# The end of a SchNet layer rewritten as one pipeline over node blocks

## What was changed

The separate programs become one. The 25 blocks are cut into seven batches (six of four blocks, one of one). Transposes, copies, both products, soft plus, residual sum and the statistics of the layer norm are issued batch by batch, with PSUM banks and SBUF buffers in pairs. All square roots follow the last batch, then the scaling of each batch and its store. The next layer's weights load at the start of the program; those of the fourth layer load when VectorE has cleared their place, ahead of the seven stores. The soft plus is written as max(z, 0) + ln(0.5 exp(-|z|) + 0.5), with no Relu on ScalarE.

```diff
+                V.memset(acc[:, :, D:X1], 1.0)
                 dve.wait_ge(done, REAL + 1)
-                take_sums(acc, narrow=True)
-        def steps(v, ask):
-            v[V.memset(acc[:, :, D:X1], 1.0)]
-        on_vector(steps)
...
-        dense([acc], [Wc], z[:, :, 0:D])
...
-        on_vector(steps, [lambda: nc.scalar.activation(w, zz, ACT.Relu), lambda: nc.scalar.activation(zz, zz, ACT.Abs),
-                          lambda: nc.scalar.activation(zz, zz, ACT.Exp, scale=-1.0),
-                          lambda: nc.scalar.activation(zz, zz, ACT.Ln, bias=1.0)])
-        y = node[3]
-        dense([u], [Wp], y)
+                take_sums(acc[:, :, 0:D], narrow=True)
...
+        batches = [(i, min(4, KN - i)) for i in range(0, KN, 4)]
+        LAST = len(batches) - 1
...
             @block.sync
...
+                sp.wait_ge(cleared.sem, 1)
+                for dst, src in ((Wlh[0:D, 0:D], a["L3_gnn_W_low"]), (Wlh[D:P, D:2 * D], a["L3_gnn_W_high"]),
+                                 (Wm[:, 2 * D:3 * D], a["L3_gnn_W_mlp"]), (att, a["L3_gnn_att_vec"].partition_broadcast(P))):
+                    sp.dma_start(dst, src).then_inc(later.sem, 16)
+                    later.base += 16
+                for b, (i, nj) in enumerate(batches):
+                    sp.wait_ge(finished.sem, finished0 + b + 1)
+                    sp.dma_start(rows_of(table3)[:, i:i + nj, :], xw[:, i:i + nj, :]).then_inc(stored.sem, 16)
+                    stored.base += 16
...
             @block.tensor
             def _(pe):
+                def turn_sums(b):
...
+                    if b >= 2:
+                        pe.wait_ge(turned_sb.sem, turned_sb0 + b - 1)
+                    for j in range(nj):
+                        last = nc.tensor.transpose(ps[0:X1, b % 2, j * P:(j + 1) * P], acc[:, i + j, :], ident[:, :])
+                    last.then_inc(turned.sem, 1)
+                def first_product(b):
...
+                    pe.wait_ge(turned_sb.sem, turned_sb0 + b + 1)
+                    if b >= 2:
+                        pe.wait_ge(normed.sem, normed0 + b - 1)
+                    for j in range(nj):
+                        last = nc.tensor.matmul(ps[:, 2 + b % 2, j * D:(j + 1) * D], acc_T[0:X1, b % 2, j * P:(j + 1) * P], Wc,
+                                                start=True, stop=True)
+                    last.then_inc(product.sem, 1)
+                def second_product(b):
...
+                    pe.wait_ge(normed.sem, normed0 + b + 1)
...
+                    for j in range(nj):
+                        last = nc.tensor.transpose(ps[0:X1, 4 + b % 2, j * P:(j + 1) * P], u[:, i + j, :], ident[:, :])
+                    last.then_inc(turned2.sem, 1)
+                    pe.wait_ge(turned_sb2.sem, turned_sb20 + b + 1)
...
+                    for j in range(nj):
+                        last = nc.tensor.matmul(ps[:, 6 + b % 2, j * D:(j + 1) * D], u_T[0:X1, b % 2, j * P:(j + 1) * P], Wp,
+                                                start=True, stop=True)
+                    last.then_inc(product2.sem, 1)
+                turn_sums(0)
+                for b in range(len(batches)):
+                    if b < LAST:
+                        turn_sums(b + 1)
+                    first_product(b)
+                    if b:
+                        second_product(b - 1)
+                second_product(LAST)
...
+            @block.scalar
+            def _(act):
+                def copy_sums(b):
...
+                    nc.scalar.copy(acc_T[0:X1, b % 2, 0:nj * P], ps[0:X1, b % 2, 0:nj * P]).then_inc(turned_sb.sem, 1)
+                def softplus_of(b):
...
+                    act.wait_ge(product.sem, product0 + b + 1)
...
+                    nc.scalar.activation(log, ps[:, 2 + b % 2, 0:nj * D], ACT.Abs).then_inc(softplus.sem, 1)
+                    act.wait_ge(softplus.sem, softplus0 + b * 3 + 1)
+                    nc.scalar.activation(log, log, ACT.Exp, scale=-1.0).then_inc(softplus.sem, 1)
+                    act.wait_ge(softplus.sem, softplus0 + b * 3 + 2)
+                    nc.scalar.activation(log, log, ACT.Ln, bias=half, scale=0.5).then_inc(softplus.sem, 1)
+                def copy_hidden(b):
...
+                    act.wait_ge(turned2.sem, turned20 + b + 1)
...
+                    nc.scalar.copy(u_T[0:X1, b % 2, 0:nj * P], ps[0:X1, 4 + b % 2, 0:nj * P]).then_inc(turned_sb2.sem, 1)
+                copy_sums(0)
+                for b in range(len(batches)):
+                    if b < LAST:
+                        copy_sums(b + 1)
+                    softplus_of(b)
+                    if b:
+                        copy_hidden(b - 1)
+                copy_hidden(LAST)
+                for b, (i, nj) in enumerate(batches):
+                    act.wait_ge(to_act.sem, to_act0 + b + 1)
+                    nc.scalar.activation(std[:, i:i + nj], var[:, i:i + nj], ACT.Sqrt).then_inc(from_act.sem, 1)
...
+                def hidden(b):
...
+                    dve.wait_ge(softplus.sem, softplus0 + b * 3 + 3)
+                    V.scalar_tensor_tensor(out=u[:, i:i + nj, 0:D], in0=ps[:, 2 + b % 2, 0:nj * D].rearrange("p (k d) -> p k d", d=D),
+                                           scalar=0.0, in1=logs[:, b % 2, 0:nj * D].rearrange("p (k d) -> p k d", d=D),
+                                           op0=ALU.max, op1=ALU.add).then_inc(normed.sem, 1)
+                def centre(b):
...
+                    V.tensor_tensor(y[:, at, :], xw[:, at, :], ps[:, 6 + b % 2, 0:nj * D].rearrange("p (k d) -> p k d", d=D),
+                                    ALU.add).then_inc(taken.sem, 1)
+                    dve.wait_ge(taken.sem, taken0 + b + 1)
+                    v[V.tensor_reduce(mean[:, at], y[:, at, :], AX, ALU.add)]
...
+                    V.tensor_scalar(var[:, at], var[:, at], 1.0 / D, EPS, ALU.mult, ALU.add).then_inc(to_act.sem, 1)
...
+                for b in range(len(batches)):
+                    hidden(b)
+                    if b:
+                        centre(b - 1)
                 V.memset(state[:, :, D:X1], 1.0)
-                v[V.memset(wbuf[:, 0:6 * D], 0.0)]
+                centre(LAST)
+                V.memset(wbuf[:, 0:6 * D], 0.0).then_inc(cleared.sem, 1)
+                for b, (i, nj) in enumerate(batches):
+                    at = slice(i, i + nj)
+                    dve.wait_ge(from_act.sem, from_act0 + b + 1)
+                    v[V.reciprocal(inv[:, at], std[:, at])]
+                    V.tensor_tensor(xw[:, at, :], y[:, at, :], bc(inv[:, at].unsqueeze(2), nj, D), ALU.mult).then_inc(finished.sem, 1)
...
-        layernorm(y, node[4], xw)
-        with nc.Block() as block:
-            @block.sync
-            def _(sp):
...
-                sp.dma_start(rows_of(table3), xw).then_inc(stored.sem, 16)
...
```

More of the change, by code:

```diff
@@ L114, in build @@
         finished = Signal(sem("nodes_finished"))
+        turned2, turned_sb2 = Signal(sem("second_turned")), Signal(sem("second_turned_sb"))
+        product2, softplus = Signal(sem("second_product")), Signal(sem("softplus_parts"))
+        cleared, later = Signal(sem("weights_cleared")), Signal(sem("later_weights"))
         class Vector:
@@ L1832, in _ @@
                 run_groups(dve, body)
+                V.memset(acc[:, :, D:X1], 1.0)
                 dve.wait_ge(done, REAL + 1)
-                take_sums(acc, narrow=True)
-        def steps(v, ask):
-            v[V.memset(acc[:, :, D:X1], 1.0)]
-        on_vector(steps)
-        z = view(x_all, 0, KN, X1)
-        u = view(x_all, KN * X1, KN, X1)
-        w = view(x_all, 2 * KN * X1, KN, D)
-        dense([acc], [Wc], z[:, :, 0:D])
[L1844 to L1852, removed]
-        on_vector(steps, [lambda: nc.scalar.activation(w, zz, ACT.Relu), lambda: nc.scalar.activation(zz, zz, ACT.Abs),
-                          lambda: nc.scalar.activation(zz, zz, ACT.Exp, scale=-1.0),
-                          lambda: nc.scalar.activation(zz, zz, ACT.Ln, bias=1.0)])
-        y = node[3]
-        dense([u], [Wp], y)
+                take_sums(acc[:, :, 0:D], narrow=True)
         table3, table4, table5 = table("table3", D), table("table4", D), table("table5", D)
@@ L1866, in build @@
         ew = view(score, 0, S, 2)
+        batches = [(i, min(4, KN - i)) for i in range(0, KN, 4)]
+        LAST = len(batches) - 1
+        u = view(x_all, KN * X1, KN, X1)
+        y, squares = node[3], node[4]
+        logs = view(x_all, 8000, 2, 256)
+        acc_T, u_T = view(x_all, 9000, 2, 512), view(x_all, 10100, 2, 512)
+        mean, var, std, inv = (small[:, k * KN:(k + 1) * KN] for k in range(4))
+        half = wbuf[:, 7 * D + 1:7 * D + 2]
+        turned0, turned_sb0, product0, turned20, turned_sb20, product20, normed0, taken0, softplus0, to_act0, from_act0, finished0 = (
+            signal.base for signal in (turned, turned_sb, product, turned2, turned_sb2, product2, normed, taken, softplus, to_act, from_act, finished))
         with nc.Block() as block:
@@ L1880, in _ @@
```

(86 more changed lines are left out.)

## The program it belongs to

```python
def ssp(x):
    return jax.nn.softplus(x) - LOG2
...
h_src = h[src]
w = ssp(edge_feats @ We1.T + be1)
w = ssp(w @ We2.T + be2)
m = h_src * w
agg = jax.ops.segment_sum(m, dst, num_segments=V)
out = ssp(agg @ Wc.T + bc)
return out @ Wp.T + bp
...
x = _layernorm(x + _L0_gnn_ref(...), axis=-1)
x = _layernorm(x + _L1_gnn_ref(...), axis=-1)   # SchNet: the code above
x = _layernorm(x + _L2_gnn_ref(...), axis=-1)   # its gathers read the stored rows of x
x = _layernorm(x + _L3_gnn_ref(...), axis=-1)
```

## Where the time went without the edit

| what | value |
|---|---|
| TensorE matmul busy | 2375.3 us (58%) |
| VectorE busy | 1992.6 us (49%) |
| ScalarE busy | 1778.7 us (44%) |
| GpSimd busy | 2542.6 us (62%) |
| last copy of the edge sums to SBUF begins and ends | 2077.01, 2079.05 us |
| first product, first transpose to last VectorE copy | 2080.03 to 2098.41 us |
| soft plus (L1853 to L1855 on ScalarE, L1852 on VectorE) | 2098.77 to 2109.66 us |
| second product | 2110.19 to 2128.58 us |
| residual sum, next layer's weight loads and their scaling | 2128.85 to 2141.38 us |
| layer norm; each VectorE pass over all 25 blocks takes 1.82 us (L286, L288 to L290, L294) | 2141.86 to 2152.24 us |
| weight loads and table store issued | 2152.70 to 2155.56 us |
| first transpose and first gather of the next layer | 2161.59, 2162.20 us |

### One profiled run, no edit

How to read it: one execution, slowest core, us unless ns; L and a number is a source line. 1 busy time by engine, 2 the same in 40 slices (tenths; PEclk the granted TensorE clock), 3 DMA queues, 4 the chain that set the end, 5 groups by cost and what they waited for, 6 DMA issues and landing times. The chain is left out here.

```text
span 4082.2 us, 49393 instructions
## 1 busy us (share of the span) xinstructions
PE 2375.3 (58%) x11270; PEld 1842.5 (45%) x11270; DVE 1992.6 (49%) x6217; ACT 1778.7 (44%) x4575; POOL 2542.6 (62%) x2653
## 2 busy tenths in 40 slices
PE   4377777211566649888854467775477774333344
PEld 2244444101455627666643355564355553333332
DVE  3488888501355636555525345565345564111115
ACT  1355554122354429988820045560045562334431
POOL 0777773067777427777716777745777754777760
PEclk8677778655555555555555578875568785665656
DMA  2454552132554312222202233432234331111110
GB/s 80 135 145 137 143 139 73 35 98 74 144 147 139 122 42 56 52 52 52 50 9 64 61 110 122 127 110 59 58 108 130 122 114 31 27 27 27 27 23 8
DMA packets 251731, 334.63 MB, mean 82 GB/s; under 512 B 90295, under 2 KB 145465, under 8 KB 251464
## 3 DMA queue, kind: packets, MB, share of 16 engines
q1 hardware_dynamic: 159944, 199.58, 15.2%
q0 software_dynamic: 91520, 131.96, 13.8%
HBM read 278.21 MB, written 53.08 MB: 81 GB/s over the span
## 5 line engine op out<-in xcount | busy, mean ns | idle before, releaser
L569 POOL DMA_INDIRECT x_all<-table,src_i x1760 | 1693.1, 962 | 938.8 <-issue 531.1
L309 POOL DMA_INDIRECT x_all<-table,src_i x880 | 844.5, 960 | 464.1 <-issue 267.5
L726 PE MATMUL ps<-x_all,arena 128*128 128x272 f32 (+1 forms) x1760 | 569.1, 484 | 207.8 <-DVE arena L1005 114.4
L726 PEld LDWEIGHTS ps<-x_all,arena 128*128 128x128 f32 x1760 | 401.6, 290 | 346.4 <-DVE x_all L969 163.3
L781 ACT ACTIVATE work<-x_all,score 128x65 f32<-128x65 f32 x1760 | 430.1, 335 | 236.8 <-PE ps L726 194.6
L347 DVE TENSOR_SCALAR arena<-lane,dsel 128x128 f32<-128x128 f32 x1320 | 281.1, 300 | 450.6 <-PE ps L372 447.5
L726 PE MATMUL ps<-work,arena 128*128 128x130 f32 x1760 | 351.9, 354 | 203.3 <-DVE x_all L1005 171.9
L655 PE MATMUL ps<-arena 128*128 x2640 | 366.6, 267 | 169.7 <-DVE x_all L851 113.0
L726 PEld LDWEIGHTS ps<-work,arena 128*128 128x128 f32 x1760 | 295.8, 242 | 243.5 <-DVE x_all L1005 205.5
L372 PE MATMUL ps<-arena 128*128 128x128 f32 x880 | 203.8, 425 | 346.6 <-ACT arena L409 346.6
L655 PEld LDWEIGHTS ps<-arena 128*128 128x128 bf16 x2640 | 268.8, 102 | 273.7 <-issue 196.4
(11 more groups left out here) (300 smaller groups left out, 3318.8 us busy)
## 6 DMA issues: line engine op xcount, KB each, us to landing
arena<-onehots SPq DMA_DIRECT2D x110, 512.0 KB
x_all<-table,src_i POOLq DMA_INDIRECT x2640
arena<-dst_in_block SPq DMA_DIRECT2D x110, 256.0 KB, 3.6
onehots<-arena SPq DMA_DIRECT2D x55, 512.0 KB, 2.7
arena<-onehots_turned SPq DMA_DIRECT2D x110, 256.0 KB
onehots_turned<-arena SPq DMA_DIRECT2D x55, 256.0 KB, 3.3
arena<-ea_in SPq DMA_DIRECT2D x440, 32.0 KB
score<-flags SPq DMA_DIRECT2D x104, 32.0 KB
```

Source lines behind the costliest of these rows:

```text
L309: pool.indirect_dma_start(out=xa[:, n, 0:D], out_offset=None, in_=table, in_offset=bass.IndirectOffsetOnAxis(ap=src_i[:, n:n + 1], axis=0) ...
L569: pool.indirect_dma_start(out=xr[:, n % (held * G), 0:width], out_offset=None, in_=table, in_offset=bass.IndirectOffsetOnAxis(ap=src_i[:, ...
L726: nc.tensor.matmul(ps[:, STEP_BANK + n % BANKS, 0:W], oh[:, s % 2, j * P:(j + 1) * P], row, start=True, stop=True).then_inc(done, 1)
```

## Measured

Change in run time: -0.34%.

After the change the kernel takes 4067.61 us, the median of seven runs (4064.75 to 4070.46), against 4082.19 us (4076.15 to 4089.93) before: a ratio of 0.9966 with a 95% interval of 0.9955 to 0.9978, or 14 us less, 9 to 18 by the interval. The profiled execution took 4067.61 us and its trace has a span of 4065.7 us, 16.5 less than before.

A forecast was written before the change was run, and what follows sets the result against it. No single engine was taken as the bound: programs in sequence put 81.6 us on the path. Loop to 60 us, last store issued near 69, then 4.5, make 73; with a 0.5 us earlier start, 8.5 saved: 4073.5 us, range 4066 to 4080.

The forecast's parts named there:

- The loop does not overlap: Loop over batches: TensorE and ScalarE, both in program order, wait for each other, so one turn is about 9.2 us.
- The feared outcome: Loop: each turn costs 11.5 us as code fetch and hand-overs add 2.3 us, giving 4087 us; chance of slower 0.06.
- From the first transpose to the last product: Pipelined loop: first copy ends about 13 us after the start, four turns bring it to 50, the rest to 60.
- From the last store's issue to the next layer: End of the stage: the 6 us from store issue to next layer shrink to about 4.5 for a small last store.
- the statistics, clearing, scaling and issue of the stores: After the last second product: VectorE's work takes some 8 us more, and the last store is issued near 69.
- the earlier start: Start of the changed stage: it comes 0.5 us earlier.
- seven programs: First transpose to the next layer's first: seven programs run one behind the other, all 81.6 us on the path.

## Review

### Why the prediction was right, and where it was too small

**The main cause.** The kernel is faster by 14 us, and 12.84 us of that lie in the changed stage, counted from VectorE's last copy of the edge sums to the next layer's first transpose. The stage is shorter because the tail, all that stands behind the second product, shrank from 33.01 to 12.25 us, which outweighs a pipelined loop that is itself slower, 57.17 against 48.55 us. The decisive run kept the new loop and put the old tail behind it: 4090.02 us against 4084.01 before the change, and a stage of 92.52 us against 84.58 before and 71.74 after. So the pipelining of products and soft plus, taken alone, loses, and the new tail saves 20.78 us.

**Where the tail's 20.76 us come from.** The largest piece is the wait for the next layer's weights. With their loads moved to the first product, and nothing else changed, the stage fell by 8.53 us and the kernel took 4070.04 us, which its time alone doesn't tell from the 4067.61 of the whole change. The rest is read from the two traces: residual sum, layer norm and scaling after the second product fell from 23.66 us (2128.58 to 2152.24), or 15.11 without the 8.55 of the wait, to 6.95 us (2135.60 to 2142.55), since the statistics of five of the seven batches lie wholly under the loop and the scaling of the weights runs beside the stores; from there to the next layer it is 5.30 us in place of 9.35, as the store goes out in pieces: the one big store moved its data behind its issue, 200 to 250 GB/s from 2157 to 2160 us, the seven small ones for the most part beside theirs, 220 to 245 GB/s from 2143 to 2145 us. 8.55 + 8.16 + 4.05 make 20.76. The last two were not split by a run of their own, so what each is worth is a reading of the traces.

**The loop does not overlap: as forecast.** The prediction said that TensorE and ScalarE, both in program order, would take turns, and that a turn would be the sum of their parts, about 9.2 us with two table loads in it. The trace shows 8.91 us, with 3.94 us of waiting for TensorE on ScalarE and 3.64 us of waiting for ScalarE on TensorE. Two runs confirm the mechanism from both sides. Without the logarithm, and so without the two loads of a turn, the turn fell by 2.56 us, the time of two loads, and the kernel took 4049.98 us. With all loads kept and TensorE's second product issued one turn later, it fell to 4.87 us, and the kernel took 4049.80 us. In the order of the change the table loads are paid in full, as they are laid end to end with TensorE's work. In the other order TensorE's own groups take 4.91 us a turn without a wait, with the loads beside them; what leaving the loads out would save there was not run.

The Trainium skill, in "ScalarE: Activation LUTs", section "What ACT_TABLE_LOAD costs", gives 1283 ns for a load and about 1380 ns for a drain with it, 2.66 us per switch. The 1.28 us of the load agree with the rows here; the drain does not: two switches fewer saved 2.56 us, and a load begins 0.02 us after the function ahead of it. The measurement decides.

**The feared outcome.** The way to be slower was a turn of 11.5 us, through code fetch and hand-overs that the rows don't show. There was no such cost; the hand-overs are 0.05 us or so.

**The sizes.** The prediction summed the stage to a saving of 8.5 us, 4073.5 in all with a range of 4066 to 4080; the time was 4067.61, inside but near the lower end, and the stage saved 12.84. By the stage alone it would have been 4069.35, inside as well. Three terms were mis-sized. From the first transpose to the last product it reckoned 60 us; it took 57.17, since the first copy came at 12.5 us instead of 13, the next four turns took 35.0 us instead of 37 (three of 8.91 and, before the short batch, one of 8.28), and the short batch with the last second product 9.7 instead of 10. From the last store's issue to the next layer it put 4.5 us, a figure that no row gave, by shrinking the 6 us of the one big store; the small last store needed 2.57 (2145.28 to 2147.85). Against that, the statistics, clearing, scaling and issue of the stores took 9.68 us instead of 9. Together 2.83 + 1.93 - 0.68 us, and 0.2 us for the earlier start, make the 4.3 us that were missing. It also counted seven programs from the first transpose on; there are six, and the sum doesn't use their number.

**What stays open.** The medians differ by 14.6 us, the stage by 12.84. Stages that no edit touched moved too: the time after this stage was 1920.6 us in the trace before and 1917.85 after, but 1922.2 with the loop alone and 1922.4 in the other order. The rest can't be told from that spread.

### What to carry to other kernels

Before cutting stages into batches, write down each engine's program in order and look for a ring: if engine A waits for B's last instruction of a turn and B for A's, a turn costs the sum of the parts between these waits, and whatever is added to them per batch, such as two table loads, is paid in full. Issuing one step a turn later, with the buffers already there, may be worth more than the batching: here it took another 18.4 us off the stage. And look at the tail first: weight loads that nothing kept from being issued earlier gave 8.5 us of the stage here without any pipeline.

### What the runs showed of the hardware that was not expected

The seven stores were issued in 3.85 us, 0.55 each, and only 2.57 us passed from the end of the last issue to the next layer, where the single store before had needed 6.03 us (2155.56 to 2161.59). The two other kernels with seven stores needed 2.55 and 2.58 us, the two with a single store 6.02 and 5.74. Abs and the copies on ScalarE, which stand between Ln and the next Exp, had no table load of their own in any batch; the loop's 14 loads are all for Exp and Ln. And the kernel before spread over 4075.67 to 4092.24 us in 19 runs, more than the whole stage gained, so that positions in one trace told the parts apart where medians could not.
